# A decoder layer on one core: every stage's steps in another order on each engine, some of them between a slot's two products

### What does this kernel compute?

```python
x = x + attn(layernorm(x))            # 16 heads of 8, causal, softmax, then a layernorm, then Wo
x = x + xattn(ctx, ctx, layernorm(x)) # one head of 128 over 64 context rows
x = x + ffn(layernorm(x))             # 8 experts, all applied, 128 -> 512 -> 128, relu
# ffn: gates = entmax(logits, alpha=1.5) over the 8 experts
#      h = relu(einsum('td,edf->etf', xt, W1) + b1); y = einsum('etf,efd->etd', h, W2) + b2
#      out = einsum('etd,te->td', y, gates)
```

### What does the change do?

All six lists of steps get new places. On TensorE and ScalarE a step whose place has a fraction below 0.5 is now run ahead of the slot's second product (on ScalarE: ahead of the evacuation of y), and one with 0.5 or more behind it; before, all ran behind. No step is added, removed or given another buffer, and no instruction inside a step changes. The diff, cut:

```diff
 Z_STEPS = [
-    Step("XL", 0, "-", sp=2),
-    Step("SZ", 0, "-", dve=2, pool=5.1),
-    Step("T1", 0, "t", pe=13, act=13, dve=13.1),
-    Step("MAX", 4, "s", pe=24.1, dve=24.1),
-    Step("MT", 0, "m", pe=26, dve=25.2, sp=27),
-    Step("MAX", 8, "s", pe=28, dve=27),
-    Step("SC", 0, "s", pe=29, act=29, pool=29.1),
-    Step("MAX", 10, "s", pe=30, dve=30),
-    Step("MT", 1, "t", pe=32, dve=32, sp=32),
-    Step("SC", 2, "s", pe=33, act=33, pool=33),
+    Step("SZ", 0, "-", dve=6.01, pool=4.5),
+    Step("T1", 0, "t", pe=13.51, act=13.01, dve=13.01),
+    Step("MAX", 4, "s", pe=25.02, dve=24.02),
+    Step("MT", 0, "m", pe=27.02, dve=26.04, sp=3),
+    Step("MAX", 8, "s", pe=28.01, dve=27.01),
+    Step("SC", 0, "s", pe=29.01, act=29.01, pool=13.5),
+    Step("MAX", 10, "s", pe=30.51, dve=30.01),
+    Step("MT", 1, "t", pe=32.52, dve=31.01, sp=3.5),
+    Step("SC", 2, "s", pe=33.51, act=33.51, pool=14.5),
+    Step("XL", 0, "-", sp=0),
...
 A_STEPS = [
-    Step("PV", 0, "t", pe=1, act=1),
-    Step("SC", 4, "s", pe=2, act=1.1, pool=1.1),
-    Step("PV", 1, "s", pe=2.2, act=2.1),
-    Step("PV", 2, "s", pe=5, act=6),
-    Step("PV", 3, "t", pe=9, act=9),
-    Step("RL", 0, "-", sp=11),
-    Step("PV", 5, "m", pe=11, act=11),
-    Step("BT", 0, "t", pe=12.2, dve=11.1),
-    Step("BT", 1, "m", pe=13.1, dve=13),
-    Step("SA", 0, "-", dve=16, pool=22),
-    Step("NA", 0, "-", act=18),
-    Step("TA", 0, "m", pe=19, act=19, dve=19),
-    Step("T2", 0, "m", pe=24, act=24, dve=24),
-    Step("XO", 0, "m", pe=28.2, dve=28.1),
-    Step("SA", 2, "-", dve=29, pool=29),
-    Step("NA", 2, "-", act=32),
-    Step("T3", 0, "m", pe=32.1, act=32.1, dve=34),
+    Step("PV", 0, "t", pe=1.02, act=2.01),
+    Step("PV", 1, "s", pe=2.01, act=2.02),
+    Step("SC", 4, "s", pe=2.51, act=2.03, pool=0),
+    Step("PV", 2, "s", pe=6.01, act=5.51),
+    Step("PV", 3, "t", pe=6.02, act=5.52),
+    Step("PV", 5, "m", pe=11.51, act=11.04),
+    Step("BT", 0, "t", pe=13.02, dve=11.01),
+    Step("BT", 1, "m", pe=13.03, dve=11.02),
+    Step("SA", 0, "-", dve=15.03, pool=9),
+    Step("NA", 0, "-", act=17.51),
+    Step("TA", 0, "m", pe=19.01, act=18.01, dve=18.01),
+    Step("T2", 0, "m", pe=25.01, act=24.01, dve=24.01),
+    Step("XO", 0, "m", pe=28.02, dve=28.01),
+    Step("SA", 2, "-", dve=28.02, pool=12),
+    Step("NA", 2, "-", act=30.01),
+    Step("T3", 0, "m", pe=32.51, act=31.01, dve=31.02),
+    Step("RL", 0, "-", sp=2),
...
 X_STEPS = [
-    Step("LG", 0, "s", pe=0, dve=0),
-    Step("TH", 0, "-", pool=1),
-    Step("TH", 1, "-", pool=2.1),
-    Step("TH", 2, "-", pool=2.2),
-    Step("GV", 0, "-", dve=7),
-    Step("GT", 0, "m", pe=9.1, act=9.1, sp=9),
-    Step("YM", 0, "-", pool=16),
-    Step("YM", 1, "-", pool=18.1),
-    Step("CP", 0, "-", pool=23),
-    Step("YM", 2, "-", pool=24),
-    Step("YM", 3, "-", pool=24.1),
-    Step("YM", 4, "-", pool=27),
-    Step("YM", 5, "-", pool=27.1),
-    Step("YM", 6, "-", pool=32),
-    Step("YM", 7, "-", pool=35),
+    Step("TH", 0, "-", pool=0.5),
+    Step("LG", 0, "s", pe=1.01, dve=1.01),
+    Step("TH", 1, "-", pool=2.5),
+    Step("TH", 2, "-", pool=3),
+    Step("GV", 0, "-", dve=7.01),
+    Step("YM", 0, "-", pool=8),
+    Step("YM", 1, "-", pool=8.5),
+    Step("GT", 0, "m", pe=9.52, act=9.52, sp=0.5),
+    Step("CP", 0, "-", pool=10),
+    Step("YM", 2, "-", pool=10.5),
+    Step("YM", 3, "-", pool=11),
+    Step("YM", 4, "-", pool=11.5),
+    Step("YM", 5, "-", pool=12.5),
+    Step("YM", 6, "-", pool=13),
+    Step("YM", 7, "-", pool=15.5),
 ]
 
 G_STEPS = [
-    Step("YT", 0, "m", pe=12.1, dve=11, sp=10),
+    Step("YT", 0, "m", pe=13.53, dve=13.02, sp=1),
 ]
 
@@ -354,9 +354,11 @@
 
         return next(s for s in self.all + (FIRST_Z if name in TABLES else []) if s[0:2] == (name, n))
 
-    def steps(self, engine, slot):
+    def steps(self, engine, slot, late=None):
+
         place = Step._fields.index(engine)
-        return [s for s in self.in_order(engine) if int(s[place]) == slot]
+        return [s for s in self.in_order(engine)
+                if int(s[place]) == slot and late in (None, s[place] % 1 >= 0.5)]
 
 
 def run_phases(eng, body):
@@ -1140,9 +1142,11 @@
                 for t in range(SLOTS):
                     if "X" in ph.parts and t < CHUNKS:
                         first_product(ph, t)
+                    for s in ph.steps("pe", t, late=False):
+                        step(ph, s)
                     if "X" in ph.parts and 0 <= t - LAG < CHUNKS:
                         second_product(ph, t - LAG)
-                    for s in ph.steps("pe", t):
+                    for s in ph.steps("pe", t, late=True):
                         step(ph, s)
 
             run_phases(pe, body)
@@ -1277,10 +1281,12 @@
                 for t in range(SLOTS):
                     if "X" in ph.parts and t < CHUNKS:
                         hidden(ph, t)
+                    for s in ph.steps("act", t, late=False):
+                        step(ph, s)
                     c = t - LAG
                     if "X" in ph.parts and 0 <= c < CHUNKS and c % FB == FB - 1:
                         evacuate_y(ph, c // FB)
-                    for s in ph.steps("act", t):
+                    for s in ph.steps("act", t, late=True):
                         step(ph, s)
 
             run_phases(act, body)
```

More of the change, by code:

```diff
@@ L170 @@
     Step("NZ", 0, "-", act=0),
-    Step("T1", 0, "m", pe=0, act=0.1, dve=0.1),
-    Step("masks", 0, "-", pool=0.1),
-    Step("constants", 0, "-", pool=0.2),
-    Step("XL", 1, "-", sp=1),
-    Step("Q", 0, "t", pe=3.1, act=4, dve=3),
-    Step("xwk", 0, "u", pe=3, act=3, dve=3.1),
-    Step("K", 0, "u", pe=6, act=4.1, dve=5, sp=6),
-    Step("cT", 0, "s", pe=8, act=6, dve=7.1),
-    Step("xwv", 0, "v", pe=7, act=8, dve=7.2),
-    Step("SZ", 1, "-", dve=7, pool=9),
-    Step("w1L", 0, "-", sp=8),
@@ L206 @@
[L206 to L213 removed]
+    Step("T1", 0, "m", pe=0, act=0.5, dve=0.5),
+    Step("masks", 0, "-", pool=0.5),
+    Step("wo", 0, "y", pe=0.5, act=3.5),
@@ new lines @@
+    Step("constants", 0, "-", pool=1),
+    Step("xwv", 0, "v", pe=1, act=1, dve=3),
+    Step("xwk", 0, "u", pe=1.5, act=2, dve=1),
+    Step("cT", 0, "s", pe=2, act=1.5, dve=1.5),
+    Step("Q", 0, "t", pe=2.5, act=2.5, dve=2),
+    Step("K", 0, "u", pe=3, act=3, dve=2.5, sp=0.5),
+    Step("SZ", 1, "-", dve=3.5, pool=1.5),
+    Step("kp", 0, "t", pe=3.5, act=4.5, dve=4.5),
+    Step("gwo", 0, "v", pe=4, dve=9),
+    Step("vp", 0, "y", pe=4.5, act=4, dve=4),
+    Step("NZ", 1, "-", act=5),
+    Step("V", 0, "u", pe=5, dve=5),
@@ new lines @@
+    Step("MAX", 0, "s", pe=5.5, dve=5.5),
+    Step("pairs", 0, "-", act=5.5, dve=14),
+    Step("MAX", 1, "t", pe=6, dve=6),
+    Step("MAX", 2, "s", pe=6.5, dve=6.5),
+    Step("MAX", 3, "t", pe=7, dve=7),
+    Step("MAX", 4, "s", pe=7.5, dve=7.5),
+    Step("cT", 1, "y", pe=8, act=6, dve=11.5),
+    Step("w1r", 0, "-", act=8.5, pool=4),
+    Step("MAX", 5, "t", pe=8.5, dve=8),
+    Step("MAX", 6, "s", pe=9, dve=8.5),
+    Step("MAX", 7, "t", pe=9.5, dve=9.5),
+    Step("MT", 0, "v", pe=10, dve=10, sp=1.5),
@@ new lines @@
+    Step("MAX", 8, "s", pe=10.5, dve=10.5),
+    Step("w1r", 1, "-", act=10.5, pool=4.5),
+    Step("MAX", 9, "t", pe=11, dve=11),
+    Step("MAX", 10, "s", pe=11.5, dve=12),
+    Step("MAX", 11, "t", pe=12, dve=12.5),
+    Step("wr", 0, "y", pe=12.5, act=7.5, dve=13.5),
+    Step("xwo", 0, "m", pe=13, act=6.5, dve=13),
+    Step("SC", 0, "s", pe=13.5, act=7, pool=2),
+    Step("SC", 1, "t", pe=14, act=8, pool=2.5),
+    Step("MT", 1, "u", pe=14.5, dve=14.5, sp=2),
+    Step("bias", 0, "v", pe=15, act=10),
@@ new lines @@
+    Step("w2", 0, "-", act=18.5, pool=8),
+    Step("TA", 0, "u", pe=18.5, act=17.5, dve=8.5),
+    Step("w2", 1, "-", act=19, pool=8.5),
+    Step("ka", 1, "v", pe=19, act=18, dve=9),
+    Step("MAX", 0, "s", pe=19.5, dve=9.5),
+    Step("MAX", 1, "t", pe=20, dve=10.5),
+    Step("SA", 2, "-", dve=20, pool=9.5),
+    Step("vo", 1, "u", pe=20.5, act=19.5, dve=11),
+    Step("w2", 2, "-", act=20.5, pool=9),
+    Step("MAX", 2, "s", pe=21, dve=11.5),
+    Step("WO", 0, "t", pe=21.5, dve=12),
+    Step("NA", 1, "-", act=21.5),
@@ new lines @@
+    Step("w1", 5, "v", pe=22, act=20, dve=14.5),
+    Step("w1", 6, "y", pe=22.5, act=21, dve=15),
+    Step("MAX", 3, "t", pe=23, dve=13),
+    Step("MAX", 4, "s", pe=23.5, dve=13.5),
+    Step("MAX", 5, "t", pe=24, dve=14),
+    Step("w2", 3, "-", act=24, pool=10),
+    Step("MAX", 6, "s", pe=24.5, dve=15.5),
+    Step("T2", 0, "v", pe=25, act=22, dve=16),
+    Step("NA", 2, "-", act=25),
+    Step("MAX", 7, "t", pe=25.5, dve=16.5),
+    Step("XS", 0, "u", pe=26, act=22.5, dve=17),
+    Step("MT", 0, "y", pe=26.5, dve=17.5, sp=2),
```

245 lines of the change are left out of this document (97 added, 148 removed).

### What does the profiler show before the change?

How to read it: one execution, slowest core, us unless ns; L and a number is a source line. 1 busy time by engine, 2 the same in 40 slices (tenths; PEclk the granted TensorE clock), 3 DMA queues, 4 the chain that set the end, 5 groups by cost and what they waited for, 6 DMA issues and landing times.

```text
span 746.9 us, 14740 instructions
## 1 busy us (share of the span) xinstructions
PE 693.2 (93%) x4779; PEld 495.2 (66%) x4801; DVE 455.9 (61%) x957; ACT 424.4 (57%) x807; POOL 361.6 (48%) x578
## 2 busy tenths in 40 slices
...
GB/s 127 187 5 128 89 1 18 1 152 64 4 18 111 119 4 17 40 188 0 8 10 164 64 2 16 113 115 2 16 42 186 0 4 1 145 1 1 39 89 14
DMA packets 35281, 43.00 MB, mean 58 GB/s; under 512 B 2722, under 2 KB 18734, under 8 KB 35246
## 3 DMA queue, kind: packets, MB, share of 16 engines
q1 hardware_dynamic: 35246, 42.55, 21.2%
...
## 4 chain that ended last, share of the span: by engine, by line
PE 46%; issue 26%; POOL 12%; DVE 7%; ACT 5%; SPq 1%; DMA 1%; POOLq 1%; DVEq 0%; ACTq 0%
PE h_ps L882 6%; POOL y_sb L831 4%; PE h_ps L883 4%; PE h_ps L884 4%; PE sbuf_s L975 4%; POOL acc L834 4%; PE y_ps L882 3%; PE y_ps L884 3%; PE y_ps L883 3%; PE sbuf_s L961 3%; POOL rstd_a L763 3%; DVE negmax L1426 2%; ACT ln L1194 2%; ACT prob L1247 2%; PE sbuf_s L938 1%
## 5 line engine op out<-in xcount | busy, mean ns | idle before, releaser
L1510 DVE SCALAR_TENSOR_TENSOR h_lo<-h_ps,h_hi 128x512 fp32r<-128x512 f32 x256 | 173.7, 684 | 152.4 <-ACT h_hi L1266 150.9
L1266 ACT ACTIVATE h_hi<-h_ps 128x512 fp32r<-128x512 f32 x256 | 153.4, 600 | 160.5 <-PE h_ps L884 158.4
L1426 DVE TENSOR_REDUCE negmax<-sbuf_s 128x4 f32<-128x1024 f32 (+1 forms) x96 | 114.2, 1214 | 15.1 <-PE sbuf_s L943 14.9
L882 PE MATMUL h_ps<-fT_lo,w_hi 128*128 128x512 f32 x256 | 118.6, 463 | 5.0 <-DVE fT_lo L1402 2.7
L1247 ACT ACTIVATE prob<-sbuf_s 128x768 f32<-128x768 f32 x128 | 99.8, 812 | 41.0 <-PE sbuf_s L961 38.0
L754 POOL TENSOR_SCALAR_AFFINE_SELECT prob<-prob 128x512 f32<-128x512 f32 x128 | 81.8, 650 | 80.4 <-ACT prob L1247 75.6
L882 PE MATMUL y_ps<-h_lo,w_hi 128*128 128x512 f32 x256 | 103.1, 403 | 1.2 <-ACT y_sb L1273 1.2
L883 PE MATMUL h_ps<-fT_hi,w_lo 128*128 128x512 f32 x256 | 101.6, 397 | 0.0
L884 PE MATMUL h_ps<-fT_hi,w_hi 128*128 128x512 f32 x256 | 101.6, 397 | 0.0
L884 PE MATMUL y_ps<-h_hi,w_hi 128*128 128x512 f32 x256 | 101.2, 395 | 0.0
L883 PE MATMUL y_ps<-h_hi,w_lo 128*128 128x512 f32 x256 | 101.1, 395 | 0.0
...
## 6 DMA issues: line engine op xcount, KB each, us to landing
...
prob<-in_ctx_dram SPq DMA_DIRECT2D x1, 512.0 KB, 4.2
prob<-in_L_ffn_b_dram SPq DMA_DIRECT2D x1, 512.0 KB
```

The lines of the kernel that those rows point to most:

```text
L882: pe.matmul(out_ap, w_hi, m_lo, start=start, stop=False)
L1266: act.activation(h_hi[:, c % HB, :], h_ps[:, c % 2, :], ACT.Relu).then_inc(hhi_made, 1)
L1426: dve.tensor_reduce(negmax[:, tile, :].rearrange("p (j g) -> p j g", g=NG)[:, j:j + 2, gs], halves[buf].rearrange("p j (g s) -> p j g s", ...
L1510: dve.scalar_tensor_tensor(out=h_lo[:, c % HB, :], in0=h_ps[:, c % 2, :], scalar=0.0, in1=h_hi[:, c % HB, :], op0=ALU.max, op1=ALU.subtrac ...
```

### How long did it take before?

| What | us |
|---|---|
| time, median of 3 runs | 737.12 (736.18 to 740.09) |
| profiled execution, first to last instruction | 746.9 |
| its set-up, to the first product of phase 2 | 126.45 |
| one round of the loop in it | 80.87 |

### What was expected?

TensorE, 93% busy, was taken as the bound. Six rounds 15.6, the round without Z 3.0, the next -0.3 and set-up 6.0 made 24.3 us, scaled to 24.0 off 737.1: 713 us, range 701 to 729.

### Did it help?

Change in run time: -3.1%.

The kernel after takes 716.57 us (median of 4 executions, 714.71 to 718.0), the kernel before 736.73 us (4 executions, 736.18 to 740.09): 20.2 us less, a ratio of the medians of 0.973. The ratio on record for this comparison is 0.969, 95% interval 0.963 to 0.974. The profiled execution of after took 714.71 us, its span is 713.0. Later jobs, with the kernel before as the base in each, added 49 executions of before (735.9 to 748.7) and 6 of after (716.8 to 728.0); over all of them the medians are 741.0 and 717.8.

The account below looks back on a forecast made before the run.

Parts of the forecast that it names:

- the set-up: Before the first full round: 3.7 us from an earlier MAX 0, about 2 at its end, together 6 us saved.
- The steady round: Each full round from 80.87 us to 78.0 to 78.5; walk gave 2.8 us saved, 2.6 taken, times six 15.6.
- slots 0 to 4: Front of a steady round: y0 covers ScalarE's copies, h5 starts 9.4 us in; 1.2 us saved.
- slots 16 to 27: Steady round: TA's wait gone, MAX 4/5 no longer wait for MAX 3; 0.75 us saved.
- slots 28 to 33: End of a steady round: T3 covers MT 1's wait, y31 waits 0.65 and T3 0.3; 0.55 us saved.
- The margins: Slack in the steady round, several under 0.3 us: no TensorE wait at PV 0, h14, h27 or h30.
- The round without Z: The 73.7 us round: gains slots 0 to 15 and TA, loses its long fT_lo wait; 3.0 us saved.
- The last round: Round after the one without Z: LG's chain ahead of l2, too little work to cover it; 0.3 us lost.
- The clock: Rival on the set-up's half-clock stretches: 6 us lost, 719 us, or 10 won, 703 us; chance 0.10 each way.
- the waits only move: Rival: chain SA 2, gated experts, masks, PV 0 makes PV 0 wait; rounds gain about 1 us, 724 us, chance 0.14.
- The blocked queues: Rival: steps ahead of high or low parts on ScalarE and DVE stall TensorE; 741 us, slower, chance 0.07.
- the price of a switch: Front of a steady round: one more block of small tiles costs 0.2 us; by the cited rule some 0.4.

Follow-up runs that it names:

- fill_first_a_old_y6: fill_max0 with the second set-up list of before and ScalarE's copy Y6 ahead of SC 0's exponential; 713.39 us, ratio to before 0.960.
- b_again: The kernel before, unchanged, profiled once more; span 739.3 us, set-up 120.34 us.
- fill_max0: The kernel after with ten more clock-keeping products where TensorE waits ahead of MAX 0; 711.92 us, ratio to before 0.959.
- ym7_first: The kernel after with a third gated expert ahead of GpSimd's masks SC 0 to SC 3; one profile, first such round 2.3 us longer.
- front_old: The kernel after with a round's first steps on TensorE, ScalarE and VectorE ordered as before; one profile, round 2.1 us longer.

### Why the prediction came out right

713 was forecast, 716.57 came, 24.0 us saved against 20.2 (or 23.2 by the medians over all jobs). Two terms were off, in opposite directions: the rounds gave 24.3 us in place of 18.3, the set-up lost some 4 us by the fastest executions in place of gaining 6. That the sum came so near is partly luck, since these errors cancel.

*The steady round*: 2.6 taken, 3.17 measured, so that it is at 77.70 and below the 78.0 to 78.5 named as the sign. By its own steps: slots 0 to 4, 1.2 forecast and 1.13 measured; slot 16 at 36.8, measured 36.67; slots 16 to 27, 0.75 and 1.01; slots 28 to 33, 0.55 and 0.49. Of the 0.57 us that were missing, 0.2 come of taking 2.6 for small margins where the walk gave 2.8, the rest of the walk, most of it in slots 5 to 27. The margins held: no wait at h14, h27, h30 or PV 0, whose masks end 1.94 us into the round (2.15 forecast). y31 waits 0.33 (0.65 forecast) and T3 hardly. Not foreseen: 0.16 at y28 for ScalarE's copy Y6. It is not SC 0's exponential that holds it up, since with Y6 ahead of that (fill_first_a_old_y6) y28 waits 0.16 all the same.

*The other rounds*: the first full one is 3.1 shorter at a like clock (81.98 in the second profile of before, 78.89 after). The round without Z gained 4.7, not 3.0, since its waits for ln shrank from 2.7 us to 0.5, more than I had counted there. The last round gained 1.1 (59.2 to 58.1) in place of losing 0.3. The five rounds of the loop gained 15.5 together. In all: 3.1 + 15.5 + 4.7 + 1.1 = 24.4 us where 18.3 were forecast; the spans from the set-up's end on, b_again's against after's, give 24.3.

*The set-up*: 6 gained was forecast. This is the step that failed: "The twelve maxima are DVE's bound from there (1.17 each), so most of it stays." MAX 0 came at 21.28 as forecast, but the wait of 2.17 us that I had walked past brought the lower clock, TensorE became the bound of the maxima (10.30 us busy of 10.30, DVE 6.23), and the fastest executions lost 4 to 5 us by the new set-up in place of gaining. fill_max0 shows this for the 3.8 us of the maxima; where the second list loses or gains is open. The profile's 8.1 us hid it, since I had taken my base from an execution with 54.6 us of half clock where another had about 37. The 41 us at the lower level that the prediction speaks of were not all of it either: the rows of that set-up have 48, with two shorter stretches from 112.4 and 122.7 us on, besides what lies before their first change. The clock was among my rivals, but with the transposes as its cause, not the wait. The transposes did no such thing. Behind an unbroken row of eleven of them and one filler product, from 9.68 us on, stand in TensorE's timeline of after:
```profile
11.82 0.82 PE L899 MATMUL sbuf_s<-ident,prob 128*128 128x128 f32 x3
12.31 0.56 PE L884 MATMUL sbuf_s<-tT_lo,wT_hi 128*128 128x512 f32 x1
12.71 0.39 PE L885 MATMUL sbuf_s<-tT_hi,wT_lo 128*128 128x512 f32 x1
12.94 0.40 PE L886 MATMUL sbuf_s<-tT_hi,wT_hi 128*128 128x512 f32 x1
13.82 0.49 PE L884 MATMUL h_ps<-tT_lo,wT_hi 128*128 128x512 f32 x1 [0.48 <-DVE fT_lo L1351]
```
Q's second and third matmul are 0.23 us apart and take 0.40, as in any round at the full level; in the kernel before K's first takes 0.80 at 15.50 and its others 0.63. So TensorE was at the 2.4 GHz level by 12.7 us, earlier than before, and K came at 13.82 where 14.1 was forecast. By the same distances the level is reached between 11 and 13.5 us in all nine profiles with the new first list, and not before 18 us in the five with the old one, in b_again only at 33. The prediction cites a rule that transposes do not count as activity as other matmuls do (the Trainium skill, TensorE: Matmul & The Clock Gate, Part 4, PE-mode transpose). That they would keep the level down by it is not borne out here; what they count for by themselves is not shown, since four filler products stand ahead of the row and one in it.

*The rival "the waits only move"* had the right mechanism (ym7_first: 2.6 us later costs 2.3 and the clock's part); it missed by 0.4 us of margin. *The blocked queues* did not come about: one such stall reaches TensorE, 0.33 at y31, where h_hi 31 stands behind NA 2 on ScalarE. (That rival's 27 us of work on DVE are 28.6 with the 0.68 of the earlier trace rows for a low part, which does not change it.) On the price of a switch, the sum with 0.2 us for one block more gave 9.4 us up to h5, and 9.46 were measured; with 0.4, by the rule cited in the prediction (the Trainium skill, TensorE: Matmul & The Clock Gate, Part 3), it would have been 9.6.

What carried the gain my working did not say, since it priced the new order as a whole: with the same lists behind both products of a slot the gain is gone, so with these lists the 3.2 us of a round hang on that place, and 1.1 to 1.3 of them lie in the first five slots (the walk above, and h5 in front_old).
